# Second attention's output through P Wv^T, norm scalars on GpSimd, and new orders on all engines of a fused two-layer transformer

### Which function is being tuned?

```python
x = x + _L0_attn_ref(_layernorm(x), ...)   # linear attention, 8 heads of 32, relu on q and k
x = x + _L0_ffn_ref(_layernorm(x), ...)    # two experts 256->512->256 (gelu, relu), a mask picks one per row
x = x + _L1_attn_ref(_layernorm(x), ...)   # 16 heads; the softmax is over features, not over rows:
#   q,k,v = x@W + b, viewed (B, T, 128, 16)
#   att = softmax(q^T k / sqrt(128))   # 128 x 128 per head: contracts over the T rows
#   y = att @ v^T                      # 128 x T per head
#   y = transpose(y, (0, 2, 1, 3)).reshape(B, -1, 128*16); y @ Wo + bo   # mixes rows through the reshape
x = x + _L1_ffn_ref(_layernorm(x), ...)    # 256->1024->256, weights rounded to -1, 0, 1 by their mean |w|, gelu
```

### What was edited?

z is gone. Its place is taken by: vt, transposes of the core's Wv (8 transposes and two ScalarE copies) in the last part of the first layer's ffn; U = (P Wv^T)^T, 8 products of 128 columns and two copies, before R is needed; o, four products per tile against R; pb and wb, which put P bv x colsum(Wo) into x in 8 VectorE operations in place of Zf's four. The add of epsilon and the shift of a norm move from VectorE to GpSimd and to more norms of ScalarE (the last layer's). wk and cols are loaded behind the first pair of x in SyncE's queue and not from ScalarE's. The first Gelu table load is an item of its own in the first attention. The lists of all four engines are new; heats 1 and 5, last in the old list, stand before the last ffn, and there are three more heats. Uncut: semaphores and buffers.

```diff
-HEAT = (13, 6, 8, 3, 6, 4, 6, 6, 4)
+HEAT = (14, 4, 4, 4, 6, 4, 6, 4, 4, 4, 4, 4)
...
 PE_ORDER = """
-heat.4 heat.0 T.0.0 heat.3 T.0.1 K.0 q.0 T.0.2 X.0 T.0.3 K.1 q.1 K.2 X.1 K.3 X.2 X.3 ks xk q.2 vk q.3 OT.0 M OT.1 pr.0
-pr.1 OT.2 pr.2 heat.8 T.1.0 T.1.1 heat.7 OT.3 H.0.0 pr.3 H.0.1 H.0.2 H.0.3 T.1.2 H.1.0 H.1.1 H.1.2 Y.0.0 H.1.3 T.1.3
-Y.0.1 H.2.0 H.2.1 H.2.2 Y.1.0 Y.1.1 H.2.3 H.3.0 ws H.3.1 H.3.2 H.3.3 fs Y.2.0 Y.2.1 Y.3.0 Y.3.1 G.0 RW.0 G.1 G.2 G.3
-RW.1 RW.2 kb.0 kb.1 kb.2 s.0 s.1 RW.3 t.0 z.0 z.1 t.1 o.0 o.1 heat.2 T.3.0 T.3.1 h3.0 h3.1 h3.2 h3.3 y3.0 y3.1 y3.2
-y3.3 heat.1 heat.5
+heat.0 heat.4 heat.11 T.0.0 heat.3 T.0.1 K.0 q.0 T.0.2 K.1 X.0 T.0.3 K.2 X.1 K.3 q.1 X.2 X.3 ks q.2 xk q.3 vk OT.0 M
+OT.1 heat.9 pr.0 pr.1 heat.8 OT.2 heat.7 pr.2 T.1.0 T.1.1 OT.3 H.0.0 pr.3 H.0.1 H.0.2 T.1.2 H.0.3 H.1.0 H.1.1 H.1.2
+T.1.3 Y.0.0 H.1.3 Y.0.1 H.2.0 H.2.1 H.2.2 Y.1.0 Y.1.1 fs H.2.3 H.3.0 ws H.3.1 H.3.2 vt.0 Y.2.0 H.3.3 vt.1 Y.2.1 Y.3.0
+Y.3.1 G.0 G.1 RW.0 RW.1 G.2 G.3 RW.2 kb.0 kb.1 kb.2 s.0 s.1 heat.10 RW.3 t.0 t.1 U.0 U.1 o.0 o.1 heat.1 T.3.0 heat.5
+T.3.1 heat.2 h3.0 h3.1 h3.2 h3.3 y3.0 y3.1 y3.2 y3.3
 """
 ACT_ORDER = """
...
-W.wk T.0.0 W.wq R.0.0 K.0 T.0.1 R.0.2 R.0.3 R.0.1 T.0.2 T.0.3 K.1 K.2 W.w0a W.w1b K.3 W.w1a q.0 q.1 W.w0b kx xk q.2
-fa.0 q.3 OT.0 M OT.1 OT.2 N.1.0 N.1.1 T.1.0 T.1.1 OT.3 H.0.0 N.1.2 H.0.1 H.0.2 H.0.3 N.1.3 H.1.0 H.1.1 T.1.2 fa.1
-T.1.3 fa.2 H.1.2 H.1.3 fa.3 W.wo0 H.2.0 H.2.1 W.wo3 H.2.2 H.2.3 H.3.0 W.wo1 H.3.1 W.wo2 H.3.2 W.k N.2.0 R.2.0 H.3.3
-N.2.1 ws R.2.1 pre.exp N.2.2 R.2.2 N.2.3 R.2.3 evG sx s.0 s.1 evR t.0 t.1 T.3.0 pre.gelu T.3.1 h3.0 h3.1 h3.2 h3.3
+W.wk T.0.0 W.wq pre.gelu T.0.1 K.0 R.0.0 R.0.1 T.0.2 K.1 T.0.3 R.0.3 W.w0a K.2 W.w1a R.0.2 q.0 K.3 W.w1b kx q.1 xk q.2
+q.3 fa.0 OT.0 M W.w0b OT.1 OT.2 N.1.0 N.1.1 T.1.0 T.1.1 OT.3 H.0.0 N.1.2 H.0.1 H.0.2 H.0.3 N.1.3 fa.1 T.1.2 H.1.0
+H.1.1 H.1.2 fa.2 T.1.3 W.wo3 H.1.3 fa.3 H.2.0 H.2.1 W.wo0 H.2.2 W.k H.2.3 pre.exp ws H.3.0 H.3.1 vt.0 H.3.2 R.2.0
+N.2.1 W.wo1 H.3.3 R.2.1 vt.1 N.2.2 R.2.2 N.2.3 R.2.3 W.wo2 evG sx s.0 s.1 t.0 evR t.1 U.0 U.1 pre.gelu N.3.0 T.3.0
+N.3.1 T.3.1 h3.0 h3.1 h3.2 h3.3
...
-S.0.0 N.0.0 S.0.1 S.0.2 N.0.1 T.0.0 S.0.3 N.0.2 K.0 T.0.1 N.0.3 T.0.2 K.1 T.0.3 K.2 K.3 ks kx lD.0 lD.1 nd.0 lN.0 nd.1
-vk lD.2 M nd.2 lW.w1a.1 lD.3 pr.0 S.1.0 pr.1 S.1.1 nm.1.0 nd.3 nm.1.1 T.1.0 T.1.1 pr.2 S.1.2 pr.3 nm.1.2 lH.0.0 mk.0
-lH.0.1 S.1.3 lW.w0b.1 lH.0.2 nm.1.3 lH.0.3 mb.0 lH.1.0 mk.1 lH.1.1 T.1.2 mb.1 mk.2 T.1.3 Y.0.0 lH.1.2 mb.2 lH.1.3 mk.3
-Y.0.1 lH.2.0 lH.2.1 Y.1.0 S.2.0 Y.1.1 lH.2.2 S.2.1 lH.2.3 lH.3.0 fs nm.2.0 lH.3.1 lH.3.2 ft.0 Y.2.0 nm.2.1 lH.3.3 ft.1
-mb.3 Y.2.1 Y.3.0 S.2.2 Y.3.1 nm.2.2 S.2.3 lR.2.2 nm.2.3 lR.2.3 ft.2 evG ft.3 lsx kb.0 kb.1 kb.2 s.0 s.1 p.0 evR ft.4
-p.1 ft.5 z.0 z.1 o.0 S.3.0 o.1 S.3.1 N.3.0 ft.6 T.3.0 N.3.1 T.3.1 ft.7 h3.0 h3.1 lg.0 h3.2 lg.2 h3.3 lg.3 y3.3
+S.0.0 N.0.0 lW.wk S.0.1 S.0.2 N.0.1 T.0.0 lW.wq N.0.2 T.0.1 S.0.3 lR.0.0 K.0 N.0.3 T.0.2 K.1 T.0.3 K.2 K.3 ks kx lD.0
+lD.1 nd.0 lN.0 nd.1 vk lD.2 lD.3 M nd.2 pr.0 S.1.0 pr.1 S.1.1 nd.3 T.1.0 T.1.1 pr.2 S.1.2 lW.w0b.0 pr.3 lH.0.0 S.1.3
+lW.w1a.1 lH.0.1 mk.0 mk.1 lH.0.2 lH.0.3 lH.1.0 mb.0 Y.0.0 lH.1.1 lH.1.2 T.1.2 T.1.3 mk.2 mb.1 Y.0.1 lH.1.3 lH.2.0
+lH.2.1 Y.1.0 S.2.0 mb.2 N.2.0 lH.2.2 Y.1.1 lH.2.3 S.2.1 fs mk.3 mb.3 lH.3.0 ft.0 lH.3.1 lH.3.2 Y.2.0 lH.3.3 Y.2.1
+lW.wo3 Y.3.0 S.2.2 Y.3.1 ft.1 S.2.3 lR.2.2 lR.2.3 evG lsx ft.2 kb.0 ft.3 kb.1 kb.2 ft.4 s.0 s.1 p.0 p.1 pb.0 evR pb.1
...
 POOL_ORDER = """
-lW.wk S.0.0 S.0.1 lW.wq S.0.2 S.0.3 lR.0.0 B.0.3 B.0.0 lR.0.1 lR.0.3 B.0.1 lR.0.2 B.0.2 lW.w0b.0 lW.w0a.1 lN.1 lN.2
-lW.w0a.0 S.1.0 lW.w1b.1 S.1.1 lN.3 S.1.2 bdiff lW.w1a.0 B.1.2 lW.w1b.0 S.1.3 B.1.0 B.1.1 wf lW.wo0 lW.wo3 S.2.0 B.1.3
-lW.wo2 S.2.1 lR.2.0 S.2.2 lR.2.1 S.2.3 lW.k.0 lW.k.1 lW.wo1 B.2.0 S.3.0 S.3.1 lg.1 B.3.0
+S.0.0 S.0.1 S.0.2 S.0.3 bdiff lR.0.1 B.0.1 lR.0.3 B.0.2 lR.0.2 B.0.0 lW.w0a.1 B.0.3 lN.1 lW.w1b.0 lN.2 lW.w0a.0
+lW.w1b.1 S.1.0 S.1.1 B.1.0 lN.3 lW.w0b.1 S.1.2 B.1.1 lW.w1a.0 S.1.3 B.1.3 B.1.2 wf S.2.0 B.2.0 S.2.1 lR.2.1 lR.2.0
+lW.wo0 lW.k.1 lW.k.0 S.2.2 lW.wo1 S.2.3 lW.wo2 S.3.0 S.3.1 B.3.0
...
-            for p in range(PAIRS):
+            load_x(0)
+            load("wk", wk)
+            sp.dma_start(cols[:], columns).then_inc(cols_in, 16)
+            for p in range(1, PAIRS):
...
-            sp.dma_start(bvc[:], bv[0:1, :].rearrange("a (h v) -> v (a h)", h=QH),
-                         allow_slow_non_contiguous=True).then_inc(w_in["bv"], 16)
+            sp.dma_start(bvr[:], bv[0].partition_broadcast(P)).then_inc(w_in["bv"], 16)
...
+                    nc.gpsimd.tensor_scalar(vare[:, n % 4, 0:w], mv[:, n % 4, 0:w, 1], EPS_LN, None,
+                                            ALU.add).then_inc(vare_ready, 1)
+                    if ("N", *at) in ACT_PLAN:
+                        nc.gpsimd.tensor_scalar(shift[:, n % 4, :], mv[:, n % 4, :, 0], -1.0, None,
+                                                ALU.mult).then_inc(nmean_ready, 1)
+                    pool.wait_ge(vare_ready, n + 1)
                     nc.gpsimd.tensor_tensor(rstd[:, n % 4, 0:w], vare[:, n % 4, 0:w], mhalf[:, 0:w],
                                             ALU.pow).then_inc(rstd_ready, 1)
+                    if ("N", *at) in ACT_PLAN:
+
+                        pool.wait_ge(rstd_ready, n + 1)
+                        pool.wait_ge(nmean_ready, shifts(n) + 1)
+                        nc.gpsimd.tensor_tensor(shift[:, n % 4, :], shift[:, n % 4, :], rstd[:, n % 4, :],
+                                                ALU.mult).then_inc(shift_ready, 1)
...
-            act.dma_start(raw["wk"][:], wk).then_inc(w_in["wk"], 16)
-            act.dma_start(cols[:], columns).then_inc(cols_in, 16)
...
+                elif kind == "vt":
+                    i, = at
+                    act.wait_ge(vt_filled, i + 1)
+                    nc.scalar.activation(WvT[:, 2 * i:2 * i + 2, :, :],
+                                         ps[:, 6 + i, :].rearrange("p (h c n) -> p h c n", h=2, c=CH),
+                                         ACT.Copy).then_inc(vt_ready, 1)
+                elif kind == "U":
+                    a, = at
+                    act.wait_ge(u_filled, a + 1)
+                    nc.scalar.activation(UT[:, a, :, :], ps[:, 3 - a, :].rearrange("p (c n) -> p c n", c=CH),
+                                         ACT.Copy).then_inc(u_ready, 1)
...
-                    w = len(tiles(k, p))
-                    for i in range(w):
-                        last = nc.vector.bn_aggr(mv[:, n % 4, i, :], stats[:, i, :])
-                    link(last)
-                    wait(dve, rstd_ready, n - 3)
-                    nc.vector.tensor_scalar(vare[:, n % 4, 0:w], mv[:, n % 4, 0:w, 1], EPS_LN, None,
-                                            ALU.add).then_inc(var_ready, 1)
+                    for i in range(len(tiles(k, p))):
+                        last = nc.vector.bn_aggr(mv[:, n % 4, i, :], stats[:, n % 8, i, :])
+                    last.then_inc(var_ready, 1)
                 elif kind == "N":
                     normal_rows(dve, *at)
-                elif kind == "nm":
-                    n = norm(*at)
-                    dve.wait_ge(rstd_ready, n + 1)
-                    nc.vector.scalar_tensor_tensor(shift[:, n % 4, :], mv[:, n % 4, :, 0], -1.0, rstd[:, n % 4, :],
-                                                   ALU.mult, ALU.mult).then_inc(shift_ready, 1)
...
-                elif kind == "z":
+                elif kind == "pb":
 
                     a, = at
-                    dve.wait_ge(z_filled, a + 1)
-                    dve.wait_ge(ws_ready, 1)
+                    dve.wait_ge(p_ready, a + 1)
                     dve.wait_ge(w_in["bv"], 16)
                     for h in (2 * a, 2 * a + 1):
-                        cs = slice(h % 2 * C, (h % 2 + 1) * C)
-                        last = nc.vector.scalar_tensor_tensor(Zf[:, h, :], wos[:, cs], bvc[:, h:h + 1], ps[:, 6 + a, cs],
-                                                              ALU.mult, ALU.add)
-                    last.then_inc(z_ready, 1)
+                        last = nc.vector.scalar_tensor_tensor(
+                            gated[:, a, h % 2 * D1:(h % 2 + 1) * D1], S[:, h, :], 1.0, bvr[:, h * D1:(h + 1) * D1], ALU.mult,
+                            ALU.mult, accum_out=pbv[:, h:h + 1])
+                    last.then_inc(pb_ready, 1)
+                elif kind == "wb":
+
+                    a, = at
+                    dve.wait_ge(pb_ready, a + 1)
+                    dve.wait_ge(ws_ready, 1)
+                    dve.wait_ge(biased, biases(2, 0))
+                    for i in range(2):
+                        wait(dve, wb_added, 2 * a + i)
+                        nc.vector.scalar_tensor_tensor(x[:, a, :], wos[:, i * C:(i + 1) * C], pbv[:, 2 * a + i:2 * a + i + 1],
+                                                       x[:, a, :], ALU.mult, ALU.add).then_inc(wb_added, 1)
                 elif kind == "o":
                     a, = at
```

(105 more changed lines are left out.)

1 line of the change is left out of this document (removed).

### What did one profiled run look like?

One profiled execution on the slowest core, in us unless ns is written; L12 is line 12 of the kernel. 1 busy time (PEld: TensorE's weight loads), 2 busy tenths in 40 slices (PEclk: granted clock), 3 DMA queues, 4 the chain that ended last, 5 costly groups with the idle time before them and its releaser, 6 DMA issues.

```text
span 158.4 us, 2400 instructions; the slowest of 8 cores (153.7 to 158.4 us)
## 1 busy us (share of the span) xinstructions
PE 138.3 (87%) x810; PEld 120.6 (76%) x810; DVE 107.8 (68%) x252; ACT 72.9 (46%) x130; POOL 68.7 (43%) x60
## 2 busy tenths in 40 slices
PE   1935799999988999899969998899499998956989
PEld 1813799979767887798868798998488886835976
DVE  1058844148894687899999859877582378894392
ACT  4014064776418647679932978804420024032520
POOL 1043639924484359500999974047910000030150
PEclk9996599999999999999999999999959999995699
DMA  4998997200000049930000000000000000000002
GB/s 58 183 400 267 309 364 242 101 2 0 6 0 0 0 132 308 371 122 0 0 0 6 2 0 0 4 0 0 0 0 0 0 4 0 0 2 0 0 0 70
DMA packets 3708, 11.70 MB, mean 74 GB/s; under 512 B 880, under 2 KB 1264, under 8 KB 3184
## 3 DMA queue, kind: packets, MB, share of 16 engines
q1 hardware_dynamic: 3408, 11.14, 21.9%
q10 hardware_dynamic: 288, 0.40, 1.0%
HBM read 11.28 MB, written 0.26 MB: 73 GB/s over the span
## 4 chain that ended last, share of the span: by engine, by line
PE 55%; DVE 24%; issue 8%; ACT 6%; DMA 5%; POOL 0%; ACTq 0%; DVEq 0%
PE ps L876 36%; PE ps L1059 6%; DMA x<-in_x 5%; PE ps L940 4%; DVE stats L656 3%; PE ps L913 3%; ACT xn L379 2%; PE ps L892 2%; DVE gated L739 2%; DVE xn L382 2%; DVE xrl L346 2%; DVE shift L672 2%; PE ps L1135 1%; DVE mask L744 1%; PE ps L1042 1%
## 5 line engine op out<-in xcount | busy, mean ns | idle before, releaser
L483 POOL TENSOR_TENSOR rstd<-vare,mhalf 128x2 f32<-128x2 f32 (+1 forms) x14 | 10.4, 740 | 40.3 <-DVE vare L665 40.1
L892 PE MATMUL ps<-ones 128*128 128x512 f32 x50 | 15.2, 452 | 3.3 <-ACT ones L505 3.3
L379 ACT ACTIVATE xn<-x,shift,rstd 128x256 f32<-128x256 f32 x16 | 8.8, 594 | 15.0 <-DVE shift L672 14.9
L497 POOL TENSOR_TENSOR x<-x,rowc 128x512 f32<-128x512 f32 x10 | 13.4, 1353 | 4.2 <-DVE xn L382 2.5
L656 DVE BATCH_NORM_STATS2 stats<-x 128x6 f32<-128x256 f32 x26 | 9.8, 416 | 7.7 <-DMA x<-in_x 7.5
L892 PEld LDWEIGHTS ps<-ones 128*128 128x128 f32 x50 | 10.5, 218 | 5.4 <-ACT ones L505 3.3
L573 ACT ACTIVATE hh<-ps,cols 128x512 fp32r<-128x512 f32 x16 | 11.1, 691 | 5.7 <-PE ps L876 5.7
L913 PE MATMUL ps<-cols,xn 128*128 128x128 f32 x36 | 6.9, 317 | 7.8 <-DVE xn L382 7.3
L913 PEld LDWEIGHTS ps<-cols,xn 128*128 128x128 f32 x36 | 4.8, 161 | 10.1 <-issue 7.8
L357 DVE TENSOR_TENSOR hl<-ps,hh 128x512 fp32r<-128x512 f32 x16 | 10.7, 683 | 1.5 <-ACT ps L574 1.0
L876 PE MATMUL ps<-w1b_h,hh 128*128 128x256 f32 x32 | 9.2, 287 | 2.2 <-DVE x L764 1.4
(11 more groups left out here) (194 smaller groups left out, 453.8 us busy)
## 6 DMA issues: line engine op xcount, KB each, us to landing
wo_raw<-in_wo SPq DMA_DIRECT2D x1, 2048.0 KB, 10.5
rowc<-in_rows SPq DMA_DIRECT2D x1, 1152.0 KB, 13.2
x<-in_x SPq DMA_DIRECT2D x4, 256.0 KB, 9.1
f1raw<-in_f SPq DMA_DIRECT2D x1, 1024.0 KB, 18.1
f2raw<-in_f SPq DMA_DIRECT2D x1, 1024.0 KB, 23.0
w0a_raw<-in_w0a SPq DMA_DIRECT2D x1, 512.0 KB, 14.4
w0b_raw<-in_w0b SPq DMA_DIRECT2D x1, 512.0 KB, 15.1
w1a_raw<-in_w1a SPq DMA_DIRECT2D x1, 512.0 KB, 15.7
```

Source lines behind the costliest of these rows:

```text
L379: last = eng.activation(xn[:, slot(k, p), i, :], x[:, t, :], ACT.Identity, bias=shift[:, n % 4, i:i + 1], scale=rstd[:, n % 4, i:i + 1])
L483: nc.gpsimd.tensor_tensor(rstd[:, n % 4, 0:w], vare[:, n % 4, 0:w], mhalf[:, 0:w], ALU.pow).then_inc(rstd_ready, 1)
L497: nc.gpsimd.tensor_tensor(xs, xs, bias.to_broadcast([P, 2, C]), ALU.add).then_inc(biased, 1)
L892: mm(ps[:, 1 if at[0] in (6, 7, 8) else 0, :], ones[:], ones[:].rearrange("p (a n) -> p a n", a=1).to_broadcast([P, 4, P]), start=True, st ...
```

### How fast was the old version?

| what | value |
|---|---|
| time, median of 3 runs | 159.59 us (158.66 to 160.5) |
| profiled execution's own time | 160.31 us |
| its span on the slowest core (core 1) | 158.4 us; all cores 153.7 to 158.4 |
| granted TensorE clock, die medians | 0.956 and 0.962 |

### What happened to the run time?

New time over old: 0.955, so faster.

The kernel after is faster: the ratio of its time to that of the kernel before, measured beside it, is 0.955, 95% interval 0.948 to 0.961, which with 159.5 us before makes 152.3 us. Runs in which a die was disturbed are left out of every ratio here (two of the four of this first comparison, which is why their plain median, 160.75 us, says nothing). In a later comparison on another chip it took 151.06 us against 159.94 us, ratio 0.947 (0.942 to 0.951); that one is the control of the last experiments.

A forecast was written before the change was run, and what follows sets the result against it. TensorE was taken to bound the long middle, a serial chain between engines the start, the second attention's end and the last ffn. Terms 1.5 + 2 - 1 + 1 + 0.5 + 2 = 6 us off 159.6 gave 153.6 us, range 150 to 158.

The forecast's parts named there:

- Start: Loading of x: with wk and columns behind its first pair in one queue they stop competing; 1.5 us less.
- First layer's ffn: No gain claimed; Wv transposes and heat 10 add about 1 us to a TensorE otherwise full.
- The gap ahead of G's last part: Second attention: TensorE's 2.03 us wait for low rows is filled by RW.1 ahead of G.2; 2 us less.
- From R to the residual: Second attention's output: shorter by 3 us on the engines alone, but VectorE becomes the limit; only 1 us counted.
- From the add to the last ffn: Second norm: ft.6 no longer delays it, but epsilon, shift and ScalarE's norm add hops; 0.5 us less than 6.75.
- Last ffn: Twelve heats in front instead of eight and no low parts on GpSimd; 2 us less than 13.9.
- The strongest way to the other side: Norm scalars queue behind GpSimd's subtractions, delaying norms, while VectorE's longer list eats the tail; time stays about 160.5 us.

The follow-up runs named there:

- the last experiments: Kernel after with old heats alone, or the last pair's mask alone back beside the fold: 152.72 and 159.30 us, beside it unedited: 151.06 us.

### Why was the prediction right on the time, and where it was not on the reasons?

The forecast was 153.6 us (150 to 158), from 159.6; measured were 152.3 us in the first comparison and 151.06 us in the second. The size is right, in part by luck: the sum left out the first layer's ffn (2.0 us), gave the start to the wrong cause, and the other terms were off both ways.

The main cause of the gain is where items and heats stand in the engines' lists and which engine makes the low parts, not the new product, the norm scalars or the queue. With each of these three put back alone the kernel took 151.93 us (0.950 of before), 150.78 us (0.935) and 151.99 us (0.950), where the kernel after has 0.947 to 0.955. What the lists decide is how long TensorE stands and how long it runs at the lower level of its clock. Those of VectorE's operations that make the mask, the gated products, the biases and the low parts of SBUF tensors wait in these traces until GpSimd's running operation ends, and TensorE stands when its next input is behind them. In the kernel before the mask of the last pair of rows stood beside GpSimd's fold of Wo: a 0.42 us operation took 2.63 us, a 0.17 us one 2.24 us, and TensorE stood 1.4 us. With that one item moved back to its old place in the new lists the kernel took 159.3 us and not 151.1: nearly all of the gain is gone. That is more than the item cost in the old lists, where the whole ffn took only 2.0 us longer than now, since the edited list also has other operations caught by the fold ahead of it and a stretch at the lower clock behind the wait; it shows what the place is worth in the new lists, not what it cost before. Moving the item in the kernel before was not tried. With the old heats alone put back the kernel took 152.72 us, 1.7 us more.

Term by term:

- Start: "Behind it in one queue they stop competing; I take 1.5 us off the path". The first statistics do start 1.5 us earlier (5.9 us against 7.3), but with the two loads alone put back in the second queue the first K matmul moved by only 0.5 us and the time stayed at 0.950 of before. This step failed: K comes behind the second pair of x. The real gain was 1.8 us by the first K matmul and 3.0 us by the end of K^T X. Part of it is the clock: with the old heats alone put back it took 17.0 us and not 15.5 from the first K matmul to that end, while the matmul itself started no later (13.9 us against 14.0). For the rest ahead of K, some 1.3 us, the trace names a cause that no run isolated. Timeline before: start us, us, engine line, operation.

```profile
10.05 1.26 POOL L341 TENSOR_TENSOR wk_l<-wk_raw,wk_h 128x512 fp32r<-128x512 f32 x1 [9.07 <-ACT wk_h L516]
...
10.14 1.19 DVE L665 TENSOR_SCALAR vare<-mv 128x2 f32<-128x2 f32 x1
...
15.10 1.69 DVE L382 TENSOR_SCALAR xn<-x,mv,rstd 128x256 f32<-128x256 f32 x2
...
15.35 1.28 POOL L341 TENSOR_TENSOR wq_l<-wq_raw,wq_h 128x512 fp32r<-128x512 f32 x1 [0.54 <-ACT wq_h L516]
```

  GpSimd's low parts of wk and wq hold up two of VectorE's operations by 1.0 us each, on the path to the first K matmul; after, VectorE computes these low parts itself (0.69 us each). That this is the rest of the start's gain is argued, not shown.

- First layer's ffn: no gain was forecast, only 1 us more for the transposes and heat 10. The transposes do cost 0.9 us (50.1 us against 51.0 with the old output computation), and still the ffn fell from 53.0 to 51.0 us: TensorE is idle for 0.9 us of it and not 2.8. This is the largest omission: the trace before had the operations of 2.63 and 2.24 us and TensorE's wait of 1.4 us in plain sight, but no term asked what the new lists do in that stage.

- The gap ahead of G's last part: "that gap is filled: 2 us less". It is filled, but from the ffn's end to TensorE's last product of R it takes 25.6 us and not 26.5. The step that failed is that a filled gap is worth its length: TensorE now stands 1.03 us ahead of RW.2 instead, for a low part of Wo that GpSimd starts late, after 2.90 us of waiting for ScalarE's high part. What the old gap cost besides is told by the eight cores of the kernel before: on six of them the granted clock was 0.5 for 3.4 us right behind it and the stage took 26.5 us, on the two where it was not, 25.0 us. Windows before behind the gap, core 1 and core 3: stretch, us, busy by engine, PEclk, DMA share, GB/s.

```profile
114.50:119.00 4.50, 4.50 (x19) 3.98 (x20) 3.90 (x8) 1.07 (x3) 1.08 (x1) 0.62 0.00 0
...
113.30:117.80 4.50, 4.47 (x25) 3.95 (x26) 4.43 (x9) 1.07 (x3) 1.11 (x1) 1.00 0.00 0
```

  In the new lists no core has that stretch. Heat 10 takes 0.9 us of the stage back (24.7 us with the old heats alone), but only 0.3 us of it reaches the second residual add.

- From R to the residual: before, x was added 5.7 us after R came, and VectorE was forecast to take over as the limit and leave 1 us of a possible 3. From TensorE's last product of R to the first add it now takes 4.7 us and not 5.8, to the second 6.4 us and not 7.0. The size of the first is right and so is its limit, for it starts when VectorE's wb.1 is done; the second, which the last ffn needs too, waits for TensorE. With z and Zf put back alone the second came after 7.2 us, and the kernel was as fast as with the new product (151.93 us; 0.950 of before): the 0.8 us are paid back by the transposes.

- From the add to the last ffn: 0.5 us less than 6.75 was forecast; from the first add it took 7.2 us, 0.5 us more, and from the second 5.5 us in both. This step failed: the hops over GpSimd and ScalarE cost more than the work that left the path. With the norm scalars put back on VectorE alone it took 5.1 us from the second add.

- Last ffn: 2 us less was forecast, from more heats and no low part on GpSimd; 3.2 us came, 10.8 to 7.6. Both reasons hold and the term was too small. The kernel before has one core whose clock stayed at the upper level there, and it took 9.2 us (core 4, window of the stage below): by this 1.6 us are the clock's, and the other 1.6 us are left for the low part. The edits agree: with the old heats alone put back the stage took 9.0 us, with one low part alone put back on GpSimd 9.0 us on the two cores whose clock stayed high.

```profile
142.20:151.40 9.20, 8.24 (x62) 7.64 (x63) 6.75 (x10) 3.36 (x8) 3.09 (x2) 1.00 0.01 2
```

- The strongest way to the other side was that norm scalars queue behind GpSimd's long subtractions. They cost 0.4 us ahead of the last ffn. Whether they cost the whole kernel anything is not shown: with them back on VectorE the median of four runs was 150.78 us, against 151.06 us for the kernel after on another chip, and the ratios to before are 0.935 (0.930 to 0.941) and 0.947 (0.942 to 0.951). The first ffn took 51.0 us either way.

The Trainium skill, SBUF — State Buffer, section "Who interferes with whom", says that VectorE and GpSimd share one pair of ports, that a VectorE operation with two SBUF inputs contends with a GpSimd instruction that reads SBUF, that one in a two-port mode, such as a tensor_scalar may enter, is blocked fully by a GpSimd instruction that started first, and that an operation with at most one SBUF input outside those modes doesn't contend. The traces agree on both sides: 0.42 us grew to 2.63 us beside the fold, while operations that read PSUM and one SBUF tensor kept their usual time (0.87 us for two of the residual adds).

### What carries over to other kernels?

Before judging a change to one engine's work, look in its timeline for operations that take several times their usual duration, and see which GpSimd operation runs then: where their place in the list can be changed so that no operation on TensorE's path stands behind them, that can be worth more than a better product. Such a place has to hold for every start time: here a mask operation that came 0.04 us behind GpSimd's fold took 2.38 us, and one that came 0.2 us ahead of it 0.17 us. A part named in a change's title should be undone alone; here three such parts were worth nothing that the times resolve, while one item's place in a list decided over 8.2 us, the number of heats over 1.7 us and one subtraction's engine over 1.4 us of its stage. Cores or runs that differ only in the clock price it without an edit, as the one core with 9.2 us in the last ffn did. An edit's cost read on one chip needs the unedited kernel beside it on the same chip.

### What did the runs show of the hardware that was not expected?

- A third level of the granted clock. In the profiled executions of two kernels on one chip, every core had one or two stretches of 6 to 15 us at 0.81, near 25 and near 60 us, while the loads and TensorE were both busy; the profiled runs of eight kernels on the other chips show only 1.0 and 0.5. Without a trace, two cores of one die had mean clocks of 0.80 to 0.83 in three executions elsewhere (168.5, 169.5 and 173.2 us). The kernel before took 160.98 us on that chip and 159.94 and 159.98 us elsewhere, so it hardly minded, while the kernel with the old heats took 160.73 us there and 152.72 us elsewhere. There the fold of Wo started just ahead of a mask operation of VectorE on six of eight cores, 2.4 us were spent on it and 5.1 us on the two operations behind it, and TensorE stood 4.0 to 4.7 us; elsewhere the mask operation came first and TensorE stood 0.9 us. That the 0.81 moved the two against each other is argued, not shown. The Trainium skill, TensorE: Matmul & The Clock Gate, Part 1, tells of a peak-current limiter that takes a die's TensorE clock to 13/16, which is 0.8125, once three of its cores run dense matmuls. The level agrees with the 0.81 of these records; the condition does not tell them apart, as all eight cores were busy with matmuls in the profiled runs that stayed at 1.0 too. Which condition set it here, no run shows.
- One wait of 7.1 us costs twice. With the mask beside the fold, TensorE stood 7.1 us and then the granted clock was 0.5 for 6.8 us on seven of eight cores and for 10.2 us on the eighth.
